# A third rotary buffer, and loads and splits one step earlier, in an attention and NF4 feed-forward block

**Profile.** The page is one execution under the profiler, slowest core; times in us unless marked ns, Lnnn a source line. Parts: engine busy times, 40 slices in busy tenths (PEclk is TensorE's granted clock), DMA queues, the critical chain, the costliest instruction groups (busy, mean ns, idle before and its releaser), DMA issues.

```text
span 1013.8 us, 13791 instructions; the slowest of 8 cores (998.2 to 1013.8 us)
## 1 busy us (share of the span) xinstructions
PE 781.3 (77%) x5129; PEld 446.0 (44%) x5129; DVE 637.6 (63%) x866; ACT 680.6 (67%) x789; POOL 466.4 (46%) x337
## 2 busy tenths in 40 slices
PE   1699988939988876868745688778786986858865
PEld 1344433414533432434313455555546754536633
DVE  6657445634477774788755498998476344454574
ACT  3489677846588786676964487887656575575771
POOL 2234244333367674665773476776722222223231
PEclk9999999869998988898957797999799999879988
DMA  9767889847767678766779689897335999999631
GB/s 278 192 182 189 241 245 242 225 140 141 219 160 182 176 164 213 199 164 147 160 157 270 168 188 207 220 220 185 95 83 157 293 267 273 287 294 275 157 83 41
DMA packets 88277, 197.30 MB, mean 195 GB/s; under 512 B 10513, under 2 KB 40977, under 8 KB 88082
## 3 DMA queue, kind: packets, MB, share of 16 engines
q1 hardware_dynamic: 76978, 172.83, 60.0%
q0 software_dynamic: 9504, 17.31, 12.5%
q10 hardware_dynamic: 1728, 6.29, 2.0%
HBM read 163.73 MB, written 49.95 MB: 211 GB/s over the span
## 4 chain that ended last, share of the span: by engine, by line
issue 21%; DVE 20%; PE 17%; DMA 15%; POOL 12%; SPq 7%; ACT 6%; DVEq 0%; POOLq 0%; ACTq 0%
DMA dq<-scaled_scales 9%; PE high_banks L738 5%; POOL stage L273 4%; ACT dq L261 3%; DVE maxima L901 2%; POOL rot L1008 2%; DVE rot L1092 2%; DMA v_rows<-v_out 2%; DVE dq L289 2%; DVE maxima L905 2%; DVE dq L283 2%; POOL r_pair L1000 2%; DMA heads_q<-q_pairs 2%; DMA dq<-in_wv 2%; PE low_banks L1561 1%
## 5 line engine op out<-in xcount | busy, mean ns | idle before, releaser
L261 ACT ACTIVATE dq<-dq 128x1024 f32<-128x1024 f32 (+1 forms) x396 | 392.7, 1046 | 94.8 <-DVE dq L279 46.9
L273 POOL TENSOR_TENSOR stage<-dq,stage 128x1024 f16<-128x1024 f32 x58 | 124.2, 2142 | 204.1 <-DVE stage L269 204.1
L738 PE MATMUL high_banks<-wv_pair,hT_all 128*128 128x512 f16 x720 | 166.0, 391 | 10.5 <-DVE v_out L639 10.5
L289 DVE SCALAR_TENSOR_TENSOR dq<-dq 128x1024 f32<-128x1024 f32 x66 | 89.7, 1359 | 101.2 <-DMA dq<-scaled_scales 100.6
L1168 POOL TENSOR_TENSOR pt_pair<-probs,pt_pair 128x1024 f16<-128x1024 f32 x48 | 114.9, 2402 | 70.5 <-ACT probs L1254 53.1
L1544 PE MATMUL high_banks<-heads_low,hT_all 128*128 128x256 f16 (+1 forms) x1152 | 123.0, 269 | 24.7 <-DMA hT_all<-weight_units 16.8
L1023 PE MATMUL low_banks<-hT_all,wt_pair 128*128 128x512 f16 (+1 forms) x552 | 111.2, 364 | 21.9 <-DVE wt_pair L451 17.5
L1544 PEld LDWEIGHTS high_banks<-heads_low,hT_all 128*128 128x128 f16 x1152 | 106.2, 100 | 42.1 <-DMA hT_all<-weight_units 19.0
L738 PEld LDWEIGHTS high_banks<-wv_pair,hT_all 128*128 128x128 f16 x720 | 71.5, 101 | 98.9 <-issue 22.7
L283 DVE SCALAR_TENSOR_TENSOR dq<-dq 128x1024 f32<-128x1024 f32 x66 | 111.4, 1687 | 1.8 <-ACT dq L261 1.6
L1008 POOL TENSOR_TENSOR rot<-rot 128x512 f32<-128x512 f32 (+1 forms) x40 | 61.7, 1542 | 95.5 <-DVE rot L1092 95.5
(11 more groups left out here) (142 smaller groups left out, 1231.7 us busy)
## 6 DMA issues: line engine op xcount, KB each, us to landing
dq<-scaled_scales SPq DMA_DIRECT2D x132, 256.0 KB, 6.9
weight_units<-stage SPq DMA_DIRECT2D x58, 512.0 KB, 8.8
hT_all<-weight_units SPq DMA_DIRECT2D x58, 512.0 KB, 19.4
v_rows<-v_out SPq DMA_DIRECT2D x16, 520.0 KB, 6.8
v_in<-v_rows SPq DMA_DIRECT2D x8, 1040.0 KB, 10.6
heads_low<-in_x SPq DMA_DIRECT2D x16, 512.0 KB, 9.2
k_pairs<-r_pair SPq DMA_DIRECT2D x32, 256.0 KB, 3.7
heads_k<-k_pairs SPq DMA_DIRECT2D x64, 128.0 KB, 6.3
```

The lines of the kernel that those rows point to most:

```text
L261: a.activation(to, from_, ACT.Prelu, bias=bias, scale=scale, alpha=slope).then_inc(s_bend, 1)
L273: pool.tensor_tensor(target(n)[:, 1, :], left[:, n % LEFTS, :], target(n)[:, 0, :], ALU.subtract).then_inc(s_wlo, 1)
L289: v.scalar_tensor_tensor(out=left[:, n % LEFTS, :], in0=left[:, n % LEFTS, :], scalar=SHIFT, in1=scale_in[:, n % 2, :], op0=ALU.add, op1=A ...
L738: mm = pe.matmul(vp[:, i % 2, n, :], hT[:, a, k, i * P:(i + 1) * P], wv_pair[:, b, k, n * CH:(n + 1) * CH], start=(k == 0 and a == b), sto ...
```

**Timings so far.**

| what | us |
|---|---|
| median of three runs | 1022.16 (1015.49 to 1024.72) |
| the profiled execution | 1015.58 |
| span of its slowest core | 1013.8 |
| VectorE / ScalarE / TensorE busy in the span | 637.6 / 680.6 / 781.3 |
| the rotary stage's sine products (L1092), first and last start | 263.2 to 519.0 |

**Reference program.**

```python
def attn(h, Wq, Wk, Wv, Wo):                 # h: 1 x 2048 x 1024, 16 heads of 64
    q, k, v = (split_heads(h @ W) for W in (Wq, Wk, Wv))
    q, k = (x * cos + rotate_every_two(x) * sin for x in (q, k))
    logits = where(causal, q @ k.T, -1e9) / sqrt(64)
    return merge_heads(softmax(logits) @ v) @ Wo

def ffn(x, codes, scales):                   # gate, up: 2752 x 1024; down: 1024 x 2752
    Wg, Wu, Wd = (NF4[c] * s_per_block_of_64 for c, s in zip(codes, scales))
    return (silu(x @ Wg.T) * (x @ Wu.T)) @ Wd.T

x = x + layernorm(attn(layernorm(x), Wq, Wk, Wv, Wo))
x = x + layernorm(ffn(layernorm(x), codes, scales))
```

**Modification.** The rotary products get three buffers in place of two; the product with the sine is written over the swapped copy, so `rot` keeps one plane, and the two tensors take the same space in all. The two weight splits of the next tile are done by ScalarE at the Q chunk and by VectorE at the Q chunk and the first K chunk. The floor of a unit, its codes' load and its scales' load each stand one period earlier, and the fourth head's high loads are issued in the last rotary tile.

```diff
@@ -307,28 +307,28 @@
         def vector_period(v, h, parts=PARTS):
             n, half = divmod(h, 2)
             for part in parts:
-                if half == 0 and part == 0 and n < UNITS:
-                    floor(v, n)
                 if half == 0 and part == 1 and 0 <= n - 1 < UNITS:
                     join(v, n - 1)
                 if half == 0 and part == 2 and 0 <= n - 1 < UNITS:
                     times_scale(v, n - 1)
                 if half == 1 and part == 0 and 0 <= n - 1 < UNITS:
                     high_part(v, n - 1)
+                if half == 1 and part == 1 and n + 1 < UNITS:
+                    floor(v, n + 1)
 
         def pool_period(pool, h, parts=PARTS):
             n, half = divmod(h, 2)
             for part in parts:
-                if part == 0 and half == 0 and n >= 1:
-                    load_codes(pool, n + 1)
+                if part == 0 and half == 1:
+                    load_codes(pool, n + 2)
                 if part == 1 and half == 1 and 0 <= n - 1 < UNITS:
                     low_part(pool, n - 1)
 
         def sync_period(sp, h):
             n, half = divmod(h, 2)
+            if half == 1 and n >= 1:
+                load_scales(sp, n + 1)
             if half == 0:
-                if n >= 2:
-                    load_scales(sp, n)
                 if 0 <= n - 2 < SPOOLED:
                     spool_unit(sp, n - 2)
 
@@ -683,6 +683,7 @@
             v.wait_ge(d_scaled, 48)
             v.memset(v_out[:, :, :].rearrange("p u (h c) -> p (u h) c", c=DV)[:, :, D:DV], 1.0).then_inc(s_ones, 1)
             row_statistics(3)
+            floor(v, 0)
             for i in range(ST):
                 if i + 3 < ST:
                     row_scales(i + 3)
@@ -923,14 +924,14 @@
             v.wait_ge(own_v.sem, own_v.at)
 
 
+        TR = 3
         c2 = ctx.enter_context(ExitStack())
         cos_sb = sb("cos_sb", [P, S], F32, c2)
-        swap = sb("swap", [P, 2, CH], F32, c2)
+        swap = sb("swap", [P, TR, CH], F32, c2)
         wt_pair = sb("wt_pair", [P, 2, 2, KT, P], F16, c2)
-        sb("rest_of_v_out", [P, 2 * HEADS * VW - 4 * KT * P], F16, c2)
         wt = sb("wt", [P, 2, KT, P], F32, c2)
         sin_sb = sb("sin_sb", [P, S], F32, c2)
-        rot = sb("rot", [P, 2, 2, CH], F32, c2)
+        rot = sb("rot", [P, TR, CH], F32, c2)
         r_pair = sb("r_pair", [P, 4, 2, CH], F16, c2)
         pq = low_banks
         for t in range(1, KT):
@@ -989,6 +990,9 @@
                     for head in ((0, 1), (2,))[t - 3]:
                         load_high(sp, head)
                         load_low(sp, head)
+                if u and c == 0 and t == KT - 1:
+                    sp.wait_ge(s_pq, last_chunk[KT - 2, 1] + 1)
+                    load_high(sp, 3)
 
         def rotate_pool(pool):
             pool.wait_ge(s_h, ST)
@@ -997,12 +1001,12 @@
             def rotated_low(n):
                 w = width(CHUNKS[n][1])
                 pool.wait_ge(s_rhi, n + 1)
-                pool.tensor_tensor(r_pair[:, n % 4, 1, 0:w], rot[:, n % 2, 0, 0:w], r_pair[:, n % 4, 0, 0:w],
+                pool.tensor_tensor(r_pair[:, n % 4, 1, 0:w], rot[:, n % TR, 0:w], r_pair[:, n % 4, 0, 0:w],
                                    ALU.subtract).then_inc(s_rlo, 1)
 
             for n, (t, u, c) in enumerate(CHUNKS):
                 w = width(u)
-                x_cos, x_sin = rot[:, n % 2, 0, 0:w], rot[:, n % 2, 1, 0:w]
+                x_cos, x_sin = rot[:, n % TR, 0:w], swap[:, n % TR, 0:w]
                 pool.wait_ge(s_t1, n + 1)
                 pool.wait_ge(s_t2, n + 1)
                 pool.tensor_tensor(x_cos, x_cos, x_sin, ALU.add).then_inc(s_r, 1)
@@ -1043,14 +1047,16 @@
                 w = width(CHUNKS[n][1])
                 a.wait_ge(s_r, n + 1)
                 need(a, d_kst[n % 4], 16 * (n // 4))
-                a.activation(r_pair[:, n % 4, 0, 0:w], rot[:, n % 2, 0, 0:w], ACT.Copy).then_inc(s_rhi, 1)
+                a.activation(r_pair[:, n % 4, 0, 0:w], rot[:, n % TR, 0:w], ACT.Copy).then_inc(s_rhi, 1)
 
             def swapped(n):
                 w = width(CHUNKS[n][1])
                 a.wait_ge(s_pq, n + 1)
-                need(a, s_t2, n - 1)
-                a.activation(swap[0:D, n % 2, 0:w], pq[D:P, n % 4, 0:w], ACT.Copy)
-                a.activation(swap[D:P, n % 2, 0:w], pq[0:D, n % 4, 0:w], ACT.Copy).then_inc(s_swap, 1)
+                need(a, s_r, n - TR + 1)
+                if n == 2:
+                    a.wait_ge(d_v[0], 16 * (ST // 2))
+                a.activation(swap[0:D, n % TR, 0:w], pq[D:P, n % 4, 0:w], ACT.Copy)
+                a.activation(swap[D:P, n % TR, 0:w], pq[0:D, n % 4, 0:w], ACT.Copy).then_inc(s_swap, 1)
 
             swapped(0)
             for n, (t, u, c) in enumerate(CHUNKS):
@@ -1059,14 +1065,14 @@
                 if n + 1 < NC:
                     swapped(n + 1)
                 if c == 0:
-                    for m in (u,) if t else range(2 * u):
+                    for m in range(2 * (1 - u)):
                         weights(t + 1, m)
                 h = period_of(t, u, c)
                 if h is not None:
                     act_period(a, h)
-                if u and c in (1, 2) and t + 2 < KT:
-                    a.wait_ge(s_wtlo, 2 * (t + 1) + c)
-                    load_projection(a, t + 2, c - 1)
+                if u and c < 2 and t + 2 < KT:
+                    a.wait_ge(s_wtlo, 2 * (t + 1) + c + 1)
+                    load_projection(a, t + 2, c)
             rotated_high(NC - 1)
 
         def rotate_vector(v):
@@ -1083,15 +1089,15 @@
             v.wait_ge(d_cos, 16)
             for n, (t, u, c) in enumerate(CHUNKS):
                 w, rows = width(u), rows_of(u, c)
-                x_cos, x_sin = rot[:, n % 2, 0, 0:w], rot[:, n % 2, 1, 0:w]
+                x_cos, x_sin = rot[:, n % TR, 0:w], swap[:, n % TR, 0:w]
                 v.wait_ge(s_swap, n + 1)
-                need(v, s_rlo, n - 1)
+                need(v, s_rlo, n - TR + 1)
                 v.tensor_tensor(x_cos, pq[:, n % 4, 0:w], cos_sb[:, rows], ALU.mult).then_inc(s_t1, 1)
                 if t == 0:
                     v.wait_ge(d_sin[c if u else SC - 1], 16)
-                v.tensor_tensor(x_sin, swap[:, n % 2, 0:w], sin_sb[:, rows], ALU.mult).then_inc(s_t2, 1)
-                if u and c < 2 and t + 1 < KT:
-                    split_low(v, t + 1, c)
+                v.tensor_tensor(x_sin, x_sin, sin_sb[:, rows], ALU.mult).then_inc(s_t2, 1)
+                if c == 0 and t + 1 < KT:
+                    split_low(v, t + 1, u)
                 if n == FLAGS_AT:
                     read_flags(v)
                 if n + ITEM_LEAD < NC:
@@ -1139,9 +1145,8 @@
 
             for u in range(2):
                 sp.wait_ge(d_v[u], 16 * (ST // 2))
-            sp.wait_ge(s_t2, NC)
+            sp.wait_ge(s_r, NC)
             load_v(0)
-            load_high(sp, 3)
             load_v(1)
             for s in range(4):
                 sp.wait_ge(d_kst[s], 16 * len(range(s, NC, 4)))
```

**Outcome.** Change in run time: -2.7%.

The changed kernel takes 989.59 us (median of 4 runs, 988.33 to 995.41) against 1023.12 us before (1015.49 to 1024.72): a ratio of 0.9732, 95% interval 0.9686 to 0.9779. That is 33.5 us less. The profiled executions have spans of 1013.8 us before and 988.8 us after on the slowest core.

The account below looks back on a forecast made before the run. The prediction took a loop of waits, with no engine full, to bound the rotary stage; 35 us there and 5 us elsewhere gave 1022 - 40 = 982 us, range 960 to 1004.

Parts of the forecast that it names:

- The loop of waits: Rotary stage: scales issue only after GpSimd's low half, so VectorE stands; scale transfers are 20.5% of 300 us, about 61 us.
- 35 us in the rotary stage: Rotary stage: gain expected from earlier scales and third buffer, below the 46 us limit because in-order queues won't pack perfectly.
- the third buffer's term: Rotary stage: third buffer lets VectorE go a chunk further before GpSimd's low half is done, aiming at 26.5 us of waits.
- the 54.6 us: Rotary stage: VectorE's 28.1 us of scale waits and 26.5 us of low-half waits together, not all to be had.
- ScalarE as the next limit: Rotary stage, some 255 us: ScalarE, 82% busy, leaves 46 us at most before it fills up.
- 5 us for everything else: Earlier scales in later stages, earlier floors, and fourth head's loads off the entry into attention: 5 us together.
- The way to the other side: Second tile's split waits for last V store; SyncE holds back feed-forward weights; time near 1030 us; chance of slower 0.03.

**Why the prediction was right in its sum and wrong in its parts.**

**The main cause of the gain is the earlier issue of the scales.** The kernel before with this one edit took 995.45 us, a ratio of 0.9781 (0.9681 to 0.9882), where the whole change has 0.9732 (0.9686 to 0.9779): 33.5 us, where I forecast 40. In the rotary stage VectorE's waits for scales fell from 21.9 to 6.7 us and the stage from 248.9 to 238.9 us, nearly as far as with the whole change (238.1). With every other part of the change in place but the scales issued as before, the kernel took 1044.26 us, slower than before.

**The loop of waits: right in the main.** I read the rotary stage as bound by no engine but by a loop: GpSimd's low half, SyncE's issue, a scale transfer (one took 6.51 us), VectorE's multiplication, the next products. With the scales put back into the changed kernel the chain of waits ran in that loop for most of the stage: 16 transfers stood in it, most of them 12 to 16 us apart, and they made 40.2% of it.

**35 us in the rotary stage: wrong, it gave 10.8.** The step that failed is the third buffer's term: in the 54.6 us that I cut to 35, I counted the 26.5 us that VectorE stood waiting for GpSimd's low half as time that would be had. The waits did go, to 0.0. But VectorE's instructions became longer by as much. On the mean of the cores the join, the instruction that puts the two halves of a decoded unit together, went from 1.98 to 3.05 us (19 of them in the stage, 20.4 us), and VectorE's busy time in the stage from 187.8 to 214.9 us for the same work. VectorE's busy time and these two waits together are 233.8 us before (187.8 + 21.9 + 24.1), 222.1 with the scales alone (191.2 + 6.7 + 24.2) and 220.3 with the whole change (214.9 + 5.4): a wait before an instruction turned into a wait inside one. The buffer, splits and fourth head's loads alone gave a ratio of 1.0051 (1.0007 to 1.0095). There the join was 2.18 us and VectorE busy 190.5 us, and the time came back as waits for scales (31.7 us), weight splits and codes. The long joins needed both halves of the change: with the scales alone put back they stayed (3.08 us), and with the earlier floors, codes and scales but without the buffer and the splits they took 1.62 us. Which of the parts it takes was not isolated.

**What the time inside the join is: shown.** The join takes two operands from SBUF and runs beside GpSimd. When GpSimd filled the low planes of the rotary stage instead of subtracting, the join took 1.33 us and the stage 218.8; when it made the same zeros by a subtraction, 2.88 us and 233.7. The Trainium skill, "SBUF — State Buffer", section "Who interferes with whom", says that a VectorE instruction with two SBUF inputs contends with a GpSimd instruction that reads SBUF, not with one that only writes it; the trace agrees, 1.33 us beside the fills and 2.88 beside the subtractions, and a join that ran together with a fill took 1.21 us. The subtractions also keep GpSimd busy longer than the fills (147.3 us in place of 111.5), so the 14.9 us between the two stages can't be put down to the join alone.

**ScalarE as the next limit: wrong.** I took ScalarE's 82% as what would stop the gain at 46 us. ScalarE's busy time stayed where it was, 188.8 us before and 190.3 after, of a stage of 238.1; VectorE, which I read as a waiting engine, is the one that filled up, to 29.90 of 30 us in two windows. With fills in place of GpSimd's subtractions the stage was 30.1 us shorter than before (248.9 to 218.8), near the 35 I had expected, with ScalarE at 188.5 us: ScalarE left that room, and GpSimd's subtractions took it.

**TensorE's clock: not what held the stage at 238.1 us.** Its granted clock was 0.92 before and 0.88 after in the rotary stage. In the run with zeros by subtraction it was 0.95 and the stage took 233.7 us, only 4.4 us less than after; with the fills, two cores at 0.88 took 217.5 and 221.3 us. A smaller part of the clock is not excluded: with the fills the two cores at 0.98 took 212.4 and 212.9 us.

**5 us for everything else: too small, and it saved the sum.** The other stages gave 17.8 us: 5.6 in rows and V, 4.5 in attention, 8.5 in feed-forward, less 0.8 lost in the output projection. The scales alone gave 5.2 in rows and V, where I had counted nothing, and 6.0 in feed-forward. VectorE's waits for scales outside the rotary stage stood in the trace of before (100.6 us in the whole span, 28.1 of them in the rotary stage), and I didn't price the rest. So 982 us came near 989.59 partly by luck: one term was 24 us too large and another 13 too small.

**The way to the other side: only one half showed.** ScalarE's wait for the last V store did come in front of the second tile's weight split, 6.4 us once on the slowest core; it was far from what would have taken the gain. The feed-forward stage, where I feared that SyncE would hold back the weights, became 8.5 us shorter.

**What to carry to other kernels.**

Where a chain of waits repeats a transfer that is issued only after the work it is needed beside, issue the transfer one step earlier before adding buffers: here that alone gave most of the gain, and the buffers without it gave nothing. Before counting an idle time of VectorE as a gain, look at what GpSimd does in that time: if VectorE's next instruction takes two operands from SBUF and GpSimd reads SBUF too, the wait can come back as a longer instruction. Compare the mean length of the same instruction before and after, and not only the waits, since busy time that grows while the number of instructions stays is a wait that the view of waits doesn't show.

**What the runs showed of the hardware that I had not expected.**

VectorE can be held back by more than one GpSimd instruction in a row. A join, 1.207 us at its shortest, took 5.62 us, and ended 1.1 us after the last of three GpSimd instructions that followed each other within 0.05 us; by the record it had even started 0.07 us ahead of the first. Eight of the 19 joins in the rotary stage of this core did the same, with 4.43 to 5.64 us. The Trainium skill, "SBUF — State Buffer", section "Summary: rules for kernel authors", has the second instruction blocked until the first finishes; in these eight the block lasted over all three. It isn't always so. A join that came during an addition ended 1.1 us after it, and here the next subtraction took 1.65 us and ended after the join (start, length, engine, line, what):

```profile
297.38 2.17 POOL L1012 TENSOR_TENSOR rot<-rot,swap 128x512 f32<-128x512 f32 x1 [0.70 <-DVE swap L1098]
298.36 2.28 DVE L283 SCALAR_TENSOR_TENSOR dq<-dq 128x1024 f32<-128x1024 f32 x1
299.52 1.65 POOL L1004 TENSOR_TENSOR r_pair<-rot,r_pair 128x256 f16<-128x256 f32 x1
```

All eight long ones met a unit's subtraction first, then an addition and a product's subtraction. What decides was not isolated.

A product that takes one operand from PSUM stayed as it was in the same stage. Two rows of the kernel after (shortest, median, longest in ns; first and last start; forms):

```profile
L1095 DVE TENSOR_TENSOR rot<-low_banks,cos_sb x40: 404/677/684, 252.5 to 500.3; 128x512 f32<-128x512 f32 x32, 128x256 f32<-128x256 f32 x8
...
L1098 DVE TENSOR_TENSOR swap<-swap,sin_sb x40: 414/1040/2434, 253.1 to 500.9; 128x512 f32<-128x512 f32 x32, 128x256 f32<-128x256 f32 x8
```

The cosine product never exceeded 684 ns; the sine product of the same size, with both operands in SBUF, had a median of 1040 and a longest of 2434 ns. Two operands are not the whole of it: the floor, which takes one operand from SBUF, took 0.374 us at its shortest, 1.18 us on the mean of this stage and still 1.06 us with the fills, and why was not isolated.
